# 64-byte starts for all SBUF tensors, and waits without scrap copies in an adaptive-layernorm block

### What is the reference?

```python
mod = (_silu(L0_c) @ L0_wmod).reshape(L0_c.shape[0], 6, 1, -1)
sa, ca, ga, sb, cb, gb = (mod[:, i] for i in range(6))
ga, gb = (bounded away from zero, 0.25 at least in size)
h = _layernorm(x) * (1 + ca) + sa
x = x + ga * attention(h, Wq, Wk, Wv, Wo)       # chunks of 128 queries see their own and the previous 128 keys
h = _layernorm(x) * (1 + cb) + sb
def geglu(x, w1, w2, w3): return gelu(x @ w1) * (x @ w2) @ w3     # 256 -> 1024 -> 256
x = x + gb * (geglu(h, w1s, w2s, w3s) + geglu of the one expert that argmax(h @ Wg) names)
```

### Which lines change?

Each SBUF tensor is now rounded up to 64 bytes, by a pad of 32 bytes behind a tensor whose size leaves 1 to 32 bytes over. In the attention five scrap operations are taken out, so that the instruction behind each carries the wait. Those of the projection and of the routed experts stay.

```diff
+LINE = 64
...
-        self.taken += -(-size // 32) * 32
-        return self.stack.enter_context(self.nc.sbuf_tensor(name, shape, dtype))
+        self.taken += -(-size // LINE) * LINE
+        tensor = self.stack.enter_context(self.nc.sbuf_tensor(name, shape, dtype))
+        if 0 < size % LINE <= LINE // 2:
+            self.stack.enter_context(self.nc.sbuf_tensor(name + "_pad", [P, LINE // 8], F32))
+        return tensor
...
             at_least(pool, s["prev_done"], n)
-            apart_on_pool(nc, g, 6)
             nc.gpsimd.affine_select(
...
             pool.wait_ge(s["xn_ready"], c - 2)
-            apart_on_pool(nc, g, 4)
             order.step(nc.gpsimd.tensor_tensor(xn[:], xn[:], g.scale_b[:, batch], ALU.mult))
             at_least(pool, h_out[r], 16 * ((c - 3) // RING))
-            apart_on_pool(nc, g, 5)
             nc.gpsimd.tensor_tensor(h[:, r], xn[:], g.shift_b[:, batch],
...
             dve.wait_ge(s["x_ready"], c - 1)
-            apart(nc, g)
             nc.vector.bn_stats(stats[:], g.x[:, c - 2, :]).then_inc(s["stats_ready"], 1)
...
             at_least(dve, s["rstd_ready"], c - 2)
-            apart(nc, g, cell=2)
             nc.vector.bn_aggr(mean_var[:], stats[:]).then_inc(s["var_ready"], 1)
```

### What does the profiler show before the change?

How to read it: one execution, slowest core, us unless ns; L and a number is a source line. 1 busy time by engine, 2 the same in 40 slices (tenths; PEclk the granted TensorE clock), 3 DMA queues, 4 the chain that set the end, 5 groups by cost and what they waited for, 6 DMA issues and landing times.

```text
span 1128.1 us, 30142 instructions
## 1 busy us (share of the span) xinstructions
PE 1047.0 (93%) x10746; PEld 973.1 (86%) x10750; DVE 799.5 (71%) x1866; ACT 620.1 (55%) x1617; POOL 539.1 (48%) x1174
## 2 busy tenths in 40 slices
PE   4999898999999997898999999999999999999995
PEld 4887577777777775888999999999999999999995
DVE  5997899999899999457554444447577766657553
ACT  3665688888788888322443333335355644535332
POOL 5674378888788887410010000023455556555442
PEclk9999899999999999898999999999999999999998
DMA  4999744554754440040131001013242344141110
GB/s 159 307 315 301 218 127 127 148 139 134 228 157 135 133 136 18 16 146 20 33 137 38 30 28 39 20 43 119 83 150 85 120 158 154 47 156 46 45 48 28
DMA packets 130018, 128.95 MB, mean 114 GB/s; under 512 B 9456, under 2 KB 119024, under 8 KB 129904
## 3 DMA queue, kind: packets, MB, share of 16 engines
q1 hardware_dynamic: 118240, 89.17, 26.1%
q0 software_dynamic: 11664, 38.28, 9.9%
HBM read 89.66 MB, written 37.75 MB: 113 GB/s over the span
## 4 chain that ended last, share of the span: by engine, by line
PE 53%; DVE 1%; issue 0%; POOL 0%; ACT 0%; POOLq 0%; DVEq 0%; ACTq 0%
PE s_ps L498 11%; PE s_ps L499 11%; PE s_ps L500 11%; PE pt_ps L1538 3%; PE pt_ps L1539 3%; PE pt_ps L1537 3%; PE pt_ps L1212 2%; PE pt_ps L1214 2%; PE pt_ps L1213 2%; PE o_ps L1515 1%; PE o_ps L1252 1%; POOL out_dram L1380 0%; DVE high_is L981 0%; DVE chunk_at L987 0%; DVE gated_y L902 0%
## 5 line engine op out<-in xcount | busy, mean ns | idle before, releaser
L498 PE MATMUL s_ps<-s_h_hi,w_lo 128*128 128x256 f32 x1152 | 325.9, 283 | 1.2 <-issue 1.1
L499 PE MATMUL s_ps<-s_h_lo,w_hi 128*128 128x256 f32 x1152 | 324.0, 281 | 0.0
L500 PE MATMUL s_ps<-s_h_hi,w_hi 128*128 128x256 f32 x1152 | 322.9, 280 | 0.0
L127 POOL TENSOR_TENSOR scrap<-scrap 128x1 f32<-128x1 f32 x322 | 76.6, 241 | 388.0 <-PE o_ps L1252 177.0
L498 PEld LDWEIGHTS s_ps<-s_h_hi,w_lo 128*128 128x128 f32 x1152 | 217.4, 189 | 1.9 <-issue 1.8
L500 PEld LDWEIGHTS s_ps<-s_h_hi,w_hi 128*128 128x128 f32 x1152 | 218.4, 190 | 0.0
L499 PEld LDWEIGHTS s_ps<-s_h_lo,w_hi 128*128 128x128 f32 x1152 | 217.9, 189 | 0.1
L1447 ACT ACTIVATE gelu<-s_ps 128x256 f32<-128x256 f32 x160 | 61.4, 384 | 176.8 <-PE s_ps L500 176.7
L785 ACT ACTIVATE gelu<-s_ps 128x256 f32<-128x256 f32 x128 | 49.3, 385 | 196.9 <-PE s_ps L500 196.9
L895 DVE TENSOR_TENSOR a<-gelu,s_ps 128x256 f32<-128x256 f32 x128 | 53.8, 421 | 143.6 <-ACT gelu L785 142.2
L732 ACT ACTIVATE probs<-s_ps,neg_max 128x128 f32<-128x128 f32 x512 | 146.8, 378 | 9.7 <-DVE neg_max L828 9.1
(11 more groups left out here) (243 smaller groups left out, 3229.4 us busy)
## 6 DMA issues: line engine op xcount, KB each, us to landing
w_raw_next<-in_W POOLq DMA_DIRECT2D x21, 1024.0 KB, 7.1
qk_scratch<-qk_hilo SPq DMA_DIRECT2D x16, 1024.0 KB, 4.7
q_stack<-qk_scratch SPq DMA_DIRECT2D x128, 128.0 KB, 3.0
k_stack<-qk_scratch SPq DMA_DIRECT2D x128, 128.0 KB, 3.1
v_scratch<-v_rows SPq DMA_DIRECT2D x16, 400.0 KB, 2.9
v_win<-v_scratch SPq DMA_DIRECT2D x32, 200.0 KB, 3.6
x_res<-in_x SPq DMA_DIRECT2D x16, 256.0 KB, 3.1
h_rows_scratch<-h SPq DMA_DIRECT2D x32, 128.0 KB, 3.0
```

The source lines that it names most:

```text
L498: nc.tensor.matmul(out, l_lo, r_hi, start=(i == 0), stop=False)
L499: nc.tensor.matmul(out, l_hi, r_lo, start=False, stop=False)
L500: last = nc.tensor.matmul(out, l_hi, r_hi, start=False, stop=(i == n - 1))
```

### How fast was the old version?

| what | before |
|---|---|
| time, median of 3 runs | 1127.79 us (1126.01 to 1130.47) |
| time of the profiled execution | 1129.7 us |
| its span | 1128.1 us |
| TensorE matmul busy | 1047.0 us (93%) |
| VectorE busy | 799.5 us (71%) |
| ScalarE busy | 620.1 us (55%) |
| GpSimd busy | 539.1 us (48%) |
| GpSimd one-column additions on scrap | 322, 76.6 us |

### What was expected?

The prediction took VectorE to set the pace in the attention and TensorE from 600 us on. From 1127.8 us it took 5 for VectorE's copies and 3 for the alignment, giving 1119.8; it predicted 1120 us, between 1092 and 1128.

### What happened to the run time?

Change in run time: -0.4%.

| what | after |
|---|---|
| time, median of 6 runs | 1122.00 us (1120.95 to 1123.68); before, 6 runs beside them: 1125.96 us (1125.41 to 1130.47) |
| ratio after / before | 0.996, 95% interval 0.9947 to 0.9973 |
| time of the profiled execution | 1123.68 us |
| its span | 1122.1 us |
| TensorE matmul busy | 1043.3 us (93%) |

The kernel became 4 us, or 0.4%, faster. The windows of the changed kernel answer; columns as there.

The account below looks back on a forecast made before the run.

Parts of the forecast that it names:

- VectorE's 64 copies give at least 64 x 0.07 = 4.5 us: Attention, VectorE: removing two scrap copies in each of 32 chunks gives at least 4.5 us.
- GpSimd's additions cost nothing, since TensorE waited only 0.6 us for the selection: Attention, GpSimd: removing 192 scrap additions of 194 ns each was counted as 0 us, given TensorE's short wait.
- The alignment gives 3 us in the likeliest case: SBUF starts, TensorE first: reads beginning mid-64 bytes might cost time; gain given about one chance in three, 3 us counted.
- the copies' 5 us: Attention, VectorE: the part of the 64 removed scrap copies' time taken as reaching the end, 5 us.
- An instruction that carries its wait could start later: Attention, VectorE and GpSimd: later starts in a quarter of 256 places, 11 us, giving about 1134 us; slower: chance 0.06.

### Why was the prediction right or wrong?

The forecast was 1120 us between 1092 and 1128; 1122.0 us were measured, 4 us less than the kernel before it (1125.96 us; ratio 0.996, interval 0.9947 to 0.9973). The direction came out and twice the size was forecast (8 us, from 1127.8); of the three terms behind it one was half right, one was wrong and one was empty. That the time came out within 2 us of the forecast is in part luck: the kernel before took 1.8 us less in the six runs beside this one than the 1127.8 us that the forecast started from.

**Main cause.** The 4 us come from the scrap operations alone: with them out and SBUF placed as before the kernel took 1121.04 us, ratio 0.9949 (0.993 to 0.9968). Of this the larger part is the 128 GpSimd additions ahead of the selection of the previous window's triangle: with these alone out the ratio was 0.9974 (0.996 to 0.9988), and 24 steady chunks of the attention lost 1.8 of the 3.3 us that they lost by the whole change (for all 32 chunks that would be 4.4 us, an estimate). They act on VectorE, which sets the pace of the attention but for one stretch of a chunk, and they do so without any semaphore. VectorE's division of the attention by its sums reads two SBUF tensors and stands still while GpSimd's selection runs, until 0.14 us after its end. With its additions out the selection is over before the division of the first half of the heads begins: that division fell from 0.315 us to 0.230 us of a chunk, from its start to the next start. When the division was replaced by a reduction with one SBUF input, which leaves out the scaling, it took 0.25 to 0.28 us beside a running selection. It is the second SBUF input that counts and not the operation: in the kernel before, an operation of the division's kind that takes its other input from PSUM ran wholly inside a selection twice, each time in 0.69 us, as it takes at the longest without one.

**"VectorE's 64 copies give at least 64 x 0.07 = 4.5 us."** The price was read rightly: 0.070 us from the copy's start to the next start ahead of the statistics, 0.061 us ahead of the variance. That all 64 count was the step that failed. Half of them, ahead of the variance, lie between the second half's reciprocal and the copy of the router logits, and this stretch took 2.84 to 2.85 us a chunk in eleven kernels, since the logits come round from that same reciprocal by TensorE, which shows no idle time from the weighing that the reciprocal lets go to the router product. Only the 32 copies ahead of the statistics count, less 0.010 us by which the statistics got longer: about 32 x 0.06 = 1.9 us. With GpSimd's additions out already, taking VectorE's copies out gave just this, 0.058 us of each of the 24 steady chunks (243.56 us instead of 244.95). With VectorE's copies alone out these chunks lost 0.8 us, 0.034 each, because the first half's division then stood still 0.017 us longer in each and other steps grew by about 0.01; the kernel took 1124.60 us beside 1127.04 (ratio 0.998, 0.9968 to 0.9992).

**"GpSimd's additions cost nothing, since TensorE waited only 0.6 us for the selection."** This is the step that was wrong. TensorE indeed did not wait, but VectorE did, inside an instruction. The profile before had the sign of it: the same division of one shape took 0.28 us at one place and 0.50 us at another, and ended 0.14 us behind a selection each time. These are the divisions of the kernel before, and the selections beside them (start us, duration us):

```profile
329.52 0.28 DVE L848 TENSOR_TENSOR att<-att_raw,inverse_sums 128x128 f32<-128x128 f32 x1
...
334.54 0.50 DVE L848 TENSOR_TENSOR att<-att_raw,inverse_sums 128x128 f32<-128x128 f32 x1
```

```profile
328.57 1.09 POOL L672 TENSOR_SCALAR_AFFINE_SELECT pt_prev<-pt 128x1024 f16<-128x1024 f16 x1
...
333.81 1.09 POOL L672 TENSOR_SCALAR_AFFINE_SELECT pt_prev<-pt 128x1024 f16<-128x1024 f16 x1
```

A group's mean of 400 ns hid this, and its idle time was 0.0. Of the 192 additions the 64 in the modulation are in fact worth nothing: with them alone out the kernel took 1127.03 us beside 1126.97, because GpSimd then waits for ScalarE ahead of the next selection, and the second half's division, which meets that selection, lies within the stretch of constant length.

**"The alignment gives 3 us in the likeliest case."** It gives nothing: with it alone the kernel took 1127.78 us beside 1127.04, ratio 1.0004 (0.9996 to 1.0013), and TensorE, ScalarE and VectorE kept their 283, 384 and 691 to 692 ns a piece. So the sum forecast 8 us where 4 came: this term was empty, the copies' 5 us should have been about 1.9, and the selection's additions, counted as nothing, give 32 x 0.085 = 2.7 us by the first half's division.

**"An instruction that carries its wait could start later."** It did not. On VectorE the statistics started 0.04 us after the end of the residual's addition whose result they wait for, where the copy had stood at the same distance. On GpSimd the selection started 0.07 us (median) after the end of the operation that it waits for, where the scrap addition had started 0.08 us after it.

What stays open: the profiled executions differ by 6.0 us, of which the 24 steady chunks are 3.3. Of the rest 0.8 us lie ahead of these chunks, 0.6 in the last steps of the attention and 1.3 behind it, and executions of one kernel differ by more than this rest (1125.41 to 1130.47 us before), so single traces don't settle it. With the one-input reduction and VectorE's copies out, where no division can stand still, GpSimd's additions were still worth 1.1 us of the 24 chunks, by a wait of VectorE for ScalarE; how this reaches ScalarE was not followed. Nor was it tried to move the logits' loop itself.

### What carries over to other kernels?

When an engine's mean for one shape differs between two places, look at what the others do at that moment: here a standstill inside an instruction showed in no list of waits, and a VectorE operation with two SBUF inputs beside a GpSimd operation is a place to look. Before counting a saving on the busiest engine, find the next point where it waits for a loop through another engine: here what was saved ahead of that point was waited away there, and only what lay outside the loop reached the end. Savings on two engines that meet in this way need not add up: here the 24 chunks gained 0.8 us from VectorE's copies, 1.7 us from GpSimd's additions, and 3.1 us from both.

### What did the hardware show that was not expected?

- A division of 128 x 128 fp32 values with both inputs in SBUF took 0.28 us with GpSimd idle, and when it began during a 1.09 us selection it ended 0.14 us after the selection's end in the rows shown (0.14 to 0.22 us in all 58 of the kernel before), up to 0.60 us long in these rows. A one-input reduction of the same size took 0.25 to 0.28 us beside the selection. Once a division began 0.01 us ahead of a selection: it took 0.26 us, and the selection 1.20 instead of 1.09.
- A one-column copy on VectorE is listed with 0.15 us, but the next instruction starts 0.07 us after it.
- Starts of SBUF tensors at multiples of 64 instead of 32 bytes changed no time that was measured here: ratio 1.0004 (0.9996 to 1.0013).
